# First attention of a four-layer kernel: value transposes in step 4, projections cut at other places

## The diff under test

The value transposes of a unit move from TensorE's second turn of step 3 to its first turn of step 4, and VectorE's split of the values moves from the end of step 3 to the head of step 4. The "kv" projection, twelve matmuls, was cut as 4 and 4 in step 1 and 4 in step 2; it becomes 3 on each side of the scores in both steps. "q0" was 4 and 4 in step 4 and 4 in step 5; it becomes 6 behind the scores of step 4 and 6 ahead of those of step 5. ScalarE evacuates "kv" behind the exponentials of step 2 in place of ahead of them, and splits the rotated keys in step 4 in place of step 3. VectorE shuffles the keys in step 3 in place of step 2. GpSimd spreads the reciprocals in step 1 in place of step 2, takes the remainder of the output weights from step 1 to step 2, builds a candidate ahead of the rotation of the keys, and computes their low part in step 4. No operation is added or left out.

```diff
@@ -361,9 +361,9 @@
                     pe.wait_ge(rope_in, NBLOCK * u + 3)
                     if b == B - 1:
                         pe.wait_ge(raw_lo, 3 * g + 3)
-                    project("kv", b + 1, 0, 4)
+                    project("kv", b + 1, 0, 3)
                 if st == 2 and this:
-                    project("kv", b + 1, 8, 12)
+                    project("kv", b + 1, 6, 9)
                 if st == 3 and before:
                     if this:
                         pe.wait_ge(rope_in, NBLOCK * u + 4)
@@ -372,31 +372,31 @@
                     pe.wait_ge(spread_done, 2 * u)
                     transpose_spread()
                 if st == 4 and this:
-                    pe.wait_ge(v_done, u + 2)
-                    project("q0", b + 1, 0, 4)
-                if st == 5 and this:
-                    project("q0", b + 1, 8, 12)
-                if st in (6, 7) and before:
-                    if this:
-                        pe.wait_ge(x_added, QT * (u - 1) + (1 if st == 6 else 3))
-                    t = {6: 1, 7: 3}[st]
-                    project_out(t, s.M[:] if this else s.S[:, t, :])
-
-            def late_turn(g, b, st, before, this):
-                u = B * g + b
-                if st == 0 and this:
-                    project("q1", b, 6, 12)
-                if st == 1 and this:
-                    project("kv", b + 1, 4, 8)
-                if st == 3 and this:
                     if before:
                         pe.wait_ge(o_norm, 2 * u)
                     else:
                         pe.wait_ge(rope_in, NBLOCK * u + 4)
                     stand(s, pe)
                     transpose_v()
+                if st == 5 and this:
+                    project("q0", b + 1, 6, 12)
+                if st in (6, 7) and before:
+                    if this:
+                        pe.wait_ge(x_added, QT * (u - 1) + (1 if st == 6 else 3))
+                    t = {6: 1, 7: 3}[st]
+                    project_out(t, s.M[:] if this else s.S[:, t, :])
+
+            def late_turn(g, b, st, before, this):
+                u = B * g + b
+                if st == 0 and this:
+                    project("q1", b, 6, 12)
+                if st == 1 and this:
+                    project("kv", b + 1, 3, 6)
+                if st == 2 and this:
+                    project("kv", b + 1, 9, 12)
                 if st == 4 and this:
-                    project("q0", b + 1, 4, 8)
+                    pe.wait_ge(v_done, u + 2)
+                    project("q0", b + 1, 0, 6)
                 if st == 5 and before:
                     if this:
                         pe.wait_ge(rope_in, NBLOCK * u + 5)
@@ -568,26 +568,27 @@
                         candidate(u, 0)
                         put_candidate(b, 0)
                         rope_rest(NBLOCK * u + 2, full)
+                    if st == 1 and before:
+                        spread_out(2 * u - 1)
+                    if st == 1 and this:
                         for i in (1, 2):
                             candidate(u, i)
                             put_candidate(b, i)
-                        if b == 1:
-                            weight_rest(3 * g + 2, raw_o, wo[0][:], wo[1][:])
-                    if st == 2 and before:
-                        spread_out(2 * u - 1)
+                    if st == 2 and this and b == 1:
+                        weight_rest(3 * g + 2, raw_o, wo[0][:], wo[1][:])
                     if st == 2 and this and b == B - 1:
                         weight_rest(3 * g + 4, raw_w[:, :, W_REST], wq[0][:, :, W_REST], wq[1][:, :, W_REST])
                     if st == 3 and this:
-                        rotate(NBLOCK * u + 3, half)
                         candidate(u, 3)
                         put_candidate(b, 3)
-                        rope_rest(NBLOCK * u + 3, half)
+                        rotate(NBLOCK * u + 3, half)
                     if st == 4:
                         if before:
                             o_rest(2 * u - 1, 1)
                         if this:
                             candidate(u, 4)
                             put_candidate(b, 4)
+                            rope_rest(NBLOCK * u + 3, half)
                     if st == 5 and this:
                         denominators(2 * u, 0)
                         candidate(u, 5)
@@ -707,8 +708,6 @@
                             nc.scalar.copy(pT[0][:, i, :], s.T[:, i, :]).then_inc(t_hi, 1)
                     if st == 0 and before:
                         o_split(2 * u - 2, 0)
-                    if st == 2 and this:
-                        rope_evacuate(NBLOCK * u + 3, None)
                     if st == 4 and before:
                         o_split(2 * u - 1, 1)
                     if st == 5 and this:
@@ -721,7 +720,9 @@
                         rope_evacuate(NBLOCK * u + 2, None)
                     if st == 1:
                         rope_split(NBLOCK * u + 2, full)
-                    if st == 3:
+                    if st == 2:
+                        rope_evacuate(NBLOCK * u + 3, None)
+                    if st == 4:
                         rope_split(NBLOCK * u + 3, half)
                     if st == 6:
                         rope_split(NBLOCK * u + 4, full)
@@ -824,6 +825,8 @@
                 for st in range(STEPS):
                     if st % 2 and (this if st >= 5 else before):
                         add_halves(g, b, st)
+                    if st == 4 and this:
+                        v_split(u + 1, (b + 1) % 2)
                     if this if st >= 3 else before:
                         for i in range(2):
                             dve.wait_ge(t_hi, 2 * (STEPS * u + st - 3) + 1 + i)
@@ -846,8 +849,6 @@
                         reciprocals(2 * u - 1)
                     if st == 5 and this:
                         reciprocals(2 * u)
-                    if st == 3 and this:
-                        v_split(u + 1, (b + 1) % 2)
                     if st == 5 and before:
                         add_output(u - 1, b - 1, 0, s.M[:] if this else s.S[:, 0, :])
                     if st == 6 and before:
@@ -865,9 +866,9 @@
                     if st == 1:
                         take_bit(1)
                     if st == 2:
-                        rope_swap(NBLOCK * u + 3, half)
                         select(u, 1)
                     if st == 3:
+                        rope_swap(NBLOCK * u + 3, half)
                         take_bit(2)
                     if st == 4:
                         select(u, 2)
```

More of the change, by code:

```diff
@@ L374, in early_turn @@
                 if st == 4 and this:
-                    pe.wait_ge(v_done, u + 2)
-                    project("q0", b + 1, 0, 4)
+                    if before:
+                        pe.wait_ge(o_norm, 2 * u)
+                    else:
+                        pe.wait_ge(rope_in, NBLOCK * u + 4)
+                    stand(s, pe)
+                    transpose_v()
                 if st == 5 and this:
-                    project("q0", b + 1, 8, 12)
+                    project("q0", b + 1, 6, 12)
                 if st in (6, 7) and before:
```

## The program it belongs to

```python
B, L, D = x.shape                       # 4, 512, 512
proj = x @ W_qkv                        # 32 query heads, 8 key and value heads, 64 wide
q, k, v = jnp.split(proj, (NQ * HD, (NQ + NKV) * HD), axis=-1)
q = _apply_rope(q.reshape(B, L, NKV, QM, HD), ...)
k = _apply_rope(k.reshape(B, L, NKV, HD), ...)
v = v.reshape(B, L, NKV, HD)
attn = jnp.einsum('bqhmd,bkhd->bhmqk', q, k) * sm_scale
attn = jnp.where(mask, -jnp.inf, attn)
w = jax.nn.softmax(jnp.concatenate([attn, sink], axis=-1), axis=-1)[..., :-1]
out = jnp.einsum('bhmqk,bkhd->bqhmd', w, v).reshape(B, L, NQ * HD)
return out @ W_out
```

## The kernel as it stood

| | |
|---|---|
| median of 3 runs | 2771.32 us (2769.81 to 2772.83) |
| profiled execution | 2773.4 us, span 2771.6 us |
| busy over the span | TensorE 89%, VectorE 71%, ScalarE 57%, GpSimd 45% |
| busy from 200 to 1200 us, inside the first attention | TensorE 941.59 us, VectorE 861.72, ScalarE 743.76, GpSimd 690.44 |
| granted TensorE clock in that stretch | 0.99 |
| products with the values, low part (L470) | x512, mean 396 ns |

### Profiler output for the unedited kernel

One profiled execution on the slowest core, in us unless ns is written; L12 is line 12 of the kernel. 1 busy time (PEld: TensorE's weight loads), 2 busy tenths in 40 slices (PEclk: granted clock), 3 DMA queues, 4 the chain that ended last, 5 costly groups with the idle time before them and its releaser, 6 DMA issues. The chain is left out here.

```text
span 2771.6 us, 38376 instructions
## 1 busy us (share of the span) xinstructions
PE 2477.1 (89%) x12364; PEld 1937.5 (70%) x12364; DVE 1981.5 (71%) x3277; ACT 1566.3 (57%) x3725; POOL 1243.3 (45%) x1100
## 2 busy tenths in 40 slices
PE   4899999999999999999968899994799998799997
PEld 3677777777777777777746677773677776688886
DVE  2788888888888888888866776766476766344544
ACT  2777777777777777777744332322476665442331
POOL 2676676767767667667642200000111111245443
PEclk7999999999999999999989999997899999899999
DMA  3222222222222222222122111113333321210000
GB/s 109 62 51 58 66 54 65 50 54 62 61 63 50 69 51 62 62 50 70 47 96 84 52 46 40 47 46 127 69 69 69 69 58 35 60 32 16 15 0 31
DMA packets 106868, 157.71 MB, mean 57 GB/s; under 512 B 14784, under 2 KB 52160, under 8 KB 105792
## 3 DMA queue, kind: packets, MB, share of 16 engines
q1 hardware_dynamic: 106688, 155.47, 20.7%
HBM read 59.86 MB, written 19.01 MB: 28 GB/s over the span
## 5 line engine op out<-in xcount | busy, mean ns | idle before, releaser
L830 DVE TENSOR_TENSOR b_pT_lo<-T,b_pT_hi 128x512 fp32r<-128x512 f32 x512 | 329.7, 684 | 67.5 <-ACT b_pT_hi L707 64.6
L783 DVE TENSOR_REDUCE b_mx<-S 128x2 f32<-128x1024 f32 x256 | 312.6, 1221 | 86.5 <-PE S L439 85.5
L676 ACT ACTIVATE b_probs<-S,b_nm 128x512 f32<-128x512 f32 x512 | 351.0, 699 | 0.0
L707 ACT CAST b_pT_hi<-T 128x512 fp32r<-128x512 f32 x512 | 275.2, 588 | 44.5 <-PE T L453 41.1
L453 PE MATMUL T<-ident,b_probs 128*128 128x128 f32 x2048 | 272.0, 276 | 18.1 <-ACT b_probs L676 18.1
L453 PEld LDWEIGHTS T<-ident,b_probs 128*128 128x128 f32 x2048 | 240.8, 142 | 62.9 <-ACT b_probs L676 32.4
L470 PE MATMUL O<-b_pT_hi,b_v 128*128 128x512 f32 x512 | 214.2, 418 | 9.6 <-DVE b_pT_lo L830 9.4
L505 POOL TENSOR_TENSOR b_rope_x<-b_rope_x,b_cos 128x512 f32<-128x512 f32 (+1 forms) x98 | 161.5, 1648 | 124.8 <-DVE b_rope_s L811 124.6
L1601 POOL TENSOR_TENSOR e_lo<-e_m,e_hi 128x512 fp32r<-128x512 f32 x32 | 41.4, 1294 | 387.1 <-ACT e_hi L1643 387.1
L470 PE MATMUL O<-b_pT_lo,b_v 128*128 128x512 f32 x512 | 202.5, 396 | 0.0
L439 PE MATMUL S<-b_kl,b_qs 128*128 128x512 f32 x512 | 183.5, 439 | 0.0
(11 more groups left out here) (254 smaller groups left out, 7176.2 us busy)
## 6 DMA issues: line engine op xcount, KB each, us to landing
b_qs<-b_rope_h SPq DMA_DIRECT2D x130, 128.0 KB, 2.3
b_qs<-b_rope_l SPq DMA_DIRECT2D x130, 128.0 KB, 2.3
d_q_raw<-in_w_ternary SPq DMA_DIRECT2D x96, 128.0 KB, 2.0
b_idx<-in_idx SPq DMA_DIRECT2D x33, 260.0 KB, 2.7
b_kh<-b_rope_h SPq DMA_DIRECT2D x66, 128.0 KB, 2.3
b_kl<-b_rope_l SPq DMA_DIRECT2D x66, 128.0 KB, 2.3
w<-b_wsel SPq DMA_DIRECT2D x32, 260.0 KB, 2.0
e_kh<-e_hi SPq DMA_DIRECT2D x64, 128.0 KB, 2.4
```

What stands on the lines that cost most here:

```text
L676: last = nc.scalar.activation(probs[:, h % 2, t, :], s.S[:, 2 * ((st - 1) % 2) + i, :], ACT.Exp, bias=nm[:, h % 2, t:t + 1], scale=SCALE, ...
L707: nc.scalar.copy(pT[0][:, i, :], s.T[:, i, :]).then_inc(t_hi, 1)
L783: nc.vector.reduce_max(mx[:, st % 2, :], s.S[:, 2 * (st % 2):2 * (st % 2) + 2, :], AX.X).then_inc(mx_done, 1)
L830: nc.vector.tensor_tensor(pT[1][:, i, :], s.T[:, i, :], pT[0][:, i, :].bitcast(F32), ALU.subtract).then_inc(t_lo, 1)
```

## Measured

Change in run time: +0.71%.

The changed kernel takes 2788.86 us (median of 4 runs, 2788.62 to 2792.4) against 2770.57 us for the kernel before on the same chip: a ratio of 1.0071, interval 1.0054 to 1.0089. It is 18.3 us slower. The profiled execution took 2788.91 us, with a span of 2787.1 us.

What follows compares the result with a forecast made beforehand. It took TensorE to bound the first attention: 2.1 us of waits removed per unit less 0.9 given back leaves 1.2, 38 us in all, so 2733 us, range 2706 to 2757.

Steps and rivals of the forecast that it cites:

- The waits that it meant to remove: First attention, TensorE per 1000 us: 29.6 us before value transposes, 10.9 before probabilities' transposes, 9.2 for spread reciprocals; 2.1 us per unit.
- The upper bound of 68 us over the 32 units: First attention: the most the change can take away, from 49.7 us of TensorE waits per 1000 us, 2.1 per unit.
- The price of the delayed query evacuation: Steps 4 to 5: ScalarE's stand for the later rotation delays casts and query evacuation, costing TensorE 0.5 to 1 us per unit.
- the sum: First attention, per unit: 2.1 us of waits removed less 0.9 us given back, net 1.2 us; 38 us in all.
- one stall of ScalarE, for the rotated keys: End of step 4: ScalarE should stand about 2 us for the rotation, after 3.13 us in step 3 before.
- In step 3 the values now wait for the subtractions: Steps 3 and 4: with the split of the values ahead of step 4's subtractions, VectorE has little room; no size given.
- The way to a slower kernel: Step 5: ScalarE's whole 3.13 us stall lands on TensorE; 3.1 less 2.1, 1 us per unit, about 2803 us.

## Afterwards

### Why the prediction was wrong

The prediction was 2733 us, 38 us faster; the kernel took 2788.86 us, 18.3 us slower.

**The waits that it meant to remove were removed: right.** TensorE's waits for the normalisation, the probabilities and the spread reciprocals, 49.7 us in the stretch from 200 to 1200 us together, are all gone from the trace after. The upper bound of 68 us over the 32 units was read correctly; what failed is the price of what takes their place.

**The price of the delayed query evacuation, "0.5 to 1 us per unit": this step failed.** In step 5 TensorE's output projection now waits for ScalarE to copy the queries out of the shared accumulator bank: 38.5 us in the 1000 us, 1.65 us per unit, where the sum had 0.9. The prediction saw the mechanism but counted only one stall of ScalarE, for the rotated keys. That one was smaller than thought, 1.23 us for the 2 us expected. But two more stood behind it, and both are waits for GpSimd: 0.69 us for the remainder of the attention output, which GpSimd reaches only after the late rotation, and 0.47 us for the low part of the keys, which it now computes behind the remainder and a candidate. The queries use the same rotation buffer as the keys, so their evacuation cannot start before that low part is done.

**The main cause of the loss is this late rotation of the keys.** VectorE's shuffle was moved from step 2 to the end of step 3, some 5 us later in a unit of 42, and GpSimd, ScalarE and then TensorE's output projection in step 5 follow it. Three runs show it. With the shuffle alone put back into step 2 the wait for the queries went from 38.5 us to none, and the time from 2788.86 to 2763.95 us. With the rotation alone made late in the kernel before, the wait appeared at 40.2 us, and the time rose to 2855.11 us. With only GpSimd's order turned, so that the low part of the keys comes 0.77 us earlier, the wait fell to 25.9 us and the time to 2771.77 us.

**"In step 3 the values now wait for the subtractions" was said, but no term of the sum carried it: the second step that failed.** The value products wait 20.4 us per 1000 us after 1.8, and the query projection 3.7 us for the split of the values: 0.96 us more per unit. The prediction took the end of the normalisation for the thing that TensorE waited on. It was one link of a VectorE chain that runs almost without a gap from step 2 into step 4, with the subtractions just ahead of it and the split just behind it; taking TensorE off that link puts it on the next one. In the kernel with the shuffle alone put back, TensorE still waits 33.6 and 11.8 us per 1000 us on that chain, and only 6 us of the expected 38 are gained. With one selection per unit of 0.72 to 2.34 us left out of the chain as well, these waits fell to 19.7 and 1.3 us and the kernel took 2719.2 us.

**The sum as it came out.** Per unit 2.10 us of waits went, and 1.65 us for the queries and 0.96 us on VectorE's chain came: TensorE's waits went from 2.46 to 2.97 us, where the prediction had them fall by 1.2. Over 31.5 units that is 16 us, of the 21.1 us by which the profile's first attention grew.

**The way to a slower kernel was named, and its time came near by luck.** It had the whole 3.13 us stall of ScalarE for the rotation land on TensorE in step 5 and gave 2803 us; a slower kernel had a chance of 0.08 in all. The place and the cause were right, the size was not. The 3.13 us were read in a unit where GpSimd has 2.35 us of output weights to do ahead of the rotation, which is one unit in four: between 200 and 1200 us this stall took 3.09 to 3.13 us in six units and 1.27 to 1.59 us in the other 18. Its 3.1 less 2.1 us per unit stands near the measured 1.65 and 0.96 less 2.10, but by other terms.

**Moving the value transposes was not the fault.** With them and the split of the values back in step 3, and all else changed, the kernel took 2817.22 us, 28 us more than the change. In the profiled execution of that kernel TensorE's busy time makes up 27.0 of the 35.1 us by which the first attention grew, at a granted clock of 0.97 for 1.00, so what the move is worth in waits alone is not shown.

### What to carry to other kernels

Before counting a wait as a gain, look one instruction back and one ahead on the engine that is waited for: if it has no gap there, the wait moves to its neighbour. When a producer is moved later because its result is not needed soon, follow its buffer too; here the last reader of a shared buffer, GpSimd, set when the next tile could enter. Each wait of an in-order engine for another is to be counted, as they add up behind each other. And a stall should be read in several units before it stands for all of them.

### What the runs showed of the hardware

Some of VectorE's own instructions became longer with no change to them. The extraction of bits and the selections of the next layer's weights, in the stretch from 200 to 1200 us (duration in ns, lowest/median/highest), before:

```profile
L764 DVE TENSOR_SCALAR b_bit<-b_idx x71: 411/426/1549, 209.2 to 1186.2; 128x520 uint16<-128x520 uint16 x71
L778 DVE COPY_PREDICATED b_two<-b_bit,b_odd x47: 737/747/761, 214.7 to 1185.5; 128x520 f32<-128x520 uint16 x47
```

and after:

```profile
L765 DVE TENSOR_SCALAR b_bit<-b_idx x70: 400/1168/2278, 207.4 to 1196.3; 128x520 uint16<-128x520 uint16 x70
L779 DVE COPY_PREDICATED b_two<-b_bit,b_odd x47: 742/1440/2706, 210.8 to 1199.7; 128x520 f32<-128x520 uint16 x47
```

The longest ones lie over GpSimd's work. In one unit of the changed kernel an extraction of VectorE began at 642.23 us, took 2.27 us, and ended 0.3 us after two GpSimd instructions that lay over it (641.62 to 643.44 and 643.43 to 644.20); the 21 others of 2.25 to 2.28 us in this stretch lie the same way. VectorE was busy 881.92 us of the 1000 after 861.72 before, although it did 1.6% fewer units in it (42.18 us each, then 42.85). The place of GpSimd's rotation explains only the longest of these. With the shuffle alone put back into step 2, the longest extraction fell from 2.28 to 1.51 us and the selection's median from 1.44 to 0.77 us, but the extraction's median stayed at 1.17 us, and over the 31.5 units VectorE was busy 1177.33 us, after 1186.24 with the late rotation and 1139.02 before the change. What this costs TensorE was not separated. The Trainium skill, "SBUF — State Buffer", section "Who interferes with whom", says that VectorE and GpSimd share a port pair, that a `tensor_scalar` in a two-port mode takes it, and that the later of the two blocks in full. The stretched extraction agrees in part: it ended only after the GpSimd instruction that began 0.61 us ahead of it, but also after the second one, which began 1.20 us behind it. No run here isolated it.
